# Edge loop of a graph network: a group's messages made ahead of spot one-hots, weights and pick one-hots

## What was changed

In VectorE's turn the call that makes the group's messages stands directly behind the addition to the totals. Before, it was the turn's last call, behind the spot one-hots of the next group, the weights and the pick one-hots. No instruction is added or taken away, and no other engine's program is changed.

```diff
--- before.py
+++ after.py
@@ -1922,12 +1922,12 @@
                     score_steps(g, m)
                     if value is not None:
                         add(g, m - 1, value)
+                    messages(g, m)
                     if more:
                         mark_spots(g, m + 1)
                     weigh(g, m)
                     if picks_on:
                         pick_places(g, m + 2)
-                    messages(g, m)
 
                 dve.sem_inc(messaged, RING)
                 dve.sem_inc(paired, 2)
```

## The computation

```python
def _L2_gnn_ref(x, edge_index, edge_weight, edge_attr, ...):
    src, dst = edge_index[0], edge_index[1]
    x_norm = _layernorm(x, ln_g, ln_b)
    q = x_norm @ Wq.T + bq
    k = x_norm @ Wk.T + bk
    v = x_norm @ Wv.T + bv
    dk = silu(edge_attr @ Wdk.T + bdk)
    dv = silu(edge_attr @ Wdv.T + bdv)
    attn = sum(q[dst] * k[src] * dk, axis=1)
    attn = silu(attn) * _cosine_cutoff(edge_weight)
    msg = v[src] * dv * attn[:, None]
    agg = segment_sum(msg, dst, num_segments=N)
    return x + agg @ Wo.T + bo
```

## Baseline

| | |
|---|---|
| time, median of 3 | 2036.98 us (2034.36 to 2037.82) |
| the profiled execution's own time | 2041.62 us |
| its span | 2039.9 us |
| PE busy | 1715.6 us (84%) |
| DVE busy | 1324.3 us (65%) |
| ACT busy | 849.0 us (42%) |
| POOL busy | 573.0 us (28%) |
| messages, L1908, x110 | 133.7 us, mean 1215 ns |
| gathers, L1734, x440 | 492.7 us, mean 1120 ns |

### Profiler output for the unedited kernel

One profiled execution on the slowest core, in us unless ns is written; L12 is line 12 of the kernel. 1 busy time (PEld: TensorE's weight loads), 2 busy tenths in 40 slices (PEclk: granted clock), 3 DMA queues, 4 the chain that ended last, 5 costly groups with the idle time before them and its releaser, 6 DMA issues. The chain is left out here.

```text
span 2039.9 us, 39338 instructions
## 1 busy us (share of the span) xinstructions
PE 1715.6 (84%) x8963; PEld 1021.2 (50%) x8964; DVE 1324.3 (65%) x3166; ACT 849.0 (42%) x1616; POOL 573.0 (28%) x542
## 2 busy tenths in 40 slices
PE   4666666599999879959949579999889999988998
PEld 2434444245655534435525346666546666655555
DVE  8877777434445421125788669999869999976323
ACT  2056666200012111113211158888758888865100
POOL 1000000001001000000011177777757777741000
PEclk8555555699999989979979889999989999999999
DMA  3000000794424463452211288888868788858300
GB/s 96 2 3 0 0 0 0 245 304 126 151 72 126 130 179 107 114 162 57 77 41 52 97 248 234 229 236 234 229 171 234 229 234 232 247 168 258 100 22 24
DMA packets 231584, 278.94 MB, mean 137 GB/s; under 512 B 79561, under 2 KB 194939, under 8 KB 231405
## 3 DMA queue, kind: packets, MB, share of 16 engines
q1 hardware_dynamic: 190157, 134.89, 22.9%
q0 software_dynamic: 41264, 142.11, 22.8%
HBM read 225.47 MB, written 51.43 MB: 136 GB/s over the span
## 5 line engine op out<-in xcount | busy, mean ns | idle before, releaser
L1734 POOL DMA_INDIRECT edge_kv<-kv,edges_src_row x440 | 492.7, 1120 | 149.0 <-issue 132.4
L1811 ACT ACTIVATE edge_d_kv<-edge_ps_d,third_d_scale 128x512 f32<-128x512 f32 x440 | 265.0, 682 | 10.2 <-PE edge_ps_d L1752 10.1
L1016 PE MATMUL layers_sums<-first_adj 128*128 128x512 f16 (+2 forms) x1200 | 232.3, 355 | 0.0
L1784 PE MATMUL edge_ps_m<-edge_message,edge_hot 128*128 128x256 f32 x880 | 221.6, 396 | 6.7
L1895 DVE SCALAR_TENSOR_TENSOR edge_prod<-edge_prod,edge_d_kv 128x256 f32<-128x256 f32 x440 | 186.2, 430 | 39.3 <-ACT edge_d_kv L1811 0.9
L650 ACT ACTIVATE first_adj<-build_part 128x1200 f32 x136 | 159.3, 1171 | 102.9 <-PE build_part L684 72.3
L1750 PE MATMUL edge_ps_d<-third_w_high,edge_attr 128*128 128x512 f16 x440 | 170.1, 387 | 17.7 <-issue 10.6
L1016 PEld LDWEIGHTS layers_sums<-first_adj 128*128 128x128 f16 x1200 | 117.8, 99 | 115.2 <-issue 8.6
L1784 PEld LDWEIGHTS edge_ps_m<-edge_message,edge_hot 128*128 128x128 f32 x880 | 154.9, 192 | 38.7 <-issue 0.3
L1751 PE MATMUL edge_ps_d<-third_w_low,edge_attr 128*128 128x512 f16 x440 | 169.8, 386 | 0.0
L1752 PE MATMUL edge_ps_d<-third_bias_parts,third_bias_row 128*128 128x512 f16 x440 | 169.5, 385 | 0.0
(11 more groups left out here) (340 smaller groups left out, 2493.9 us busy)
## 6 DMA issues: line engine op xcount, KB each, us to landing
adj_copy<-first_adj SPq DMA_DIRECT2D x5, 3200.0 KB
edge_dst_all<-dst_place SPq DMA_DIRECT2D x110, 128.0 KB
edge_attr<-attr_parts SPq DMA_DIRECT2D x440, 32.0 KB
first_tables<-attr_t POOLq DMA_DIRECT2D x32, 416.0 KB, 4.2
first_tables<-attr_t SPq DMA_DIRECT2D x64, 208.0 KB, 2.7
attr_parts<-first_tables SPq DMA_DIRECT2D x128, 104.0 KB, 2.5
ending_ring<-adj_copy SPq DMA_DIRECT2D x4, 3200.0 KB
edge_kv<-kv,edges_src_row POOLq DMA_INDIRECT x440
```

Source lines behind the costliest of these rows:

```text
L1016: last = nc.tensor.matmul(sums[:, g % 2, h, 0:width(c)], parts(p, s)[:, part * D + h * P:part * D + (h + 1) * P], matrix(p, c, s), start=( ...
L1734: nc.gpsimd.indirect_dma_start(kv[:, step % (RING * G), :], None, io["kv"], bass.IndirectOffsetOnAxis(ap=src_row[:, step:step + 1], axis=0 ...
L1784: last = nc.tensor.matmul(to, hot[:, m % 2 * G + k, :], message[:, m % 2 * G + k, :], start=(k == 0), stop=True, skip_group_check=True)
L1811: nc.scalar.activation(d_kv[:, m % 2 * G + k, :], ps_d[:, k, :], ACT.Silu, scale=d_scale[:, 0:1]).then_inc(activated, 1)
```

## Expected

The prediction took the loop between ScalarE and VectorE to bound the edge loop's turn: 0.62 us later on about 100 of 110 turns, +62 us, forecast 2098 us, range 2076 to 2113 us.

## On the chip

Change in run time: +3.2%.

The kernel with the change takes 2103.76 us (median of 4 executions, 2099.12 to 2104.37) against 2037.4 us for the kernel before beside it: a ratio of 1.0321, 95% interval 1.0302 to 1.0339. It is 3.2% slower. The span of the profiled execution grew from 2039.9 to 2102.3 us. That is 62.4 us where the medians differ by 66.4 us: the profiled execution of the kernel before took 2041.62 us, 4.2 us above its median.

What follows compares the result with a forecast made beforehand.

Steps and rivals of the forecast that it cites:

- the loop between ScalarE and VectorE: In the edge loop, ScalarE's in-order work, the scores and the next addition were taken to close each 5.62 us turn.
- The delay per turn: Weights put back by about 1.15 us, with 0.67 us of slack less the hand-over, start ScalarE's hot scalings 0.62 us later.
- the hand-over from the weights to the hot scalings: From VectorE's weights to ScalarE's scalings: weights ending at about 1602.56 let the scalings start at about 1602.70.
- The number of turns that pay: In the edge loop, about 100 of 110 turns pay the 0.62 us, +62 us in all.
- the pause at the border of two passes of the unrolled loop: Edge loop's stall of 1450 to 1500, VectorE busy 29.46 of 50 us, was to absorb the delay.
- The other side: POOL's gathers or PE set the 5.62 us; messages release gathers and scatter 1.1 us sooner: about 2030 us; faster, 0.04.

## Review

### Why the prediction came out right, and which of its sizes were off

**The main cause.** The messages' multiplication, 1.22 us on VectorE, went in front of the small multiplication that makes the edge weights (0.16 us), and ScalarE's hot scalings (the scaling of the spot one-hots by the weights) need these weights. ScalarE works in order: gate, copy of the sums, four hot scalings, four activations. VectorE's scores need the activations, and the next addition and the next gate need the scores. So a late weight goes once around this loop in every turn, and the turn grew from 5.62 to 6.29 us. The kernel went from 2037.4 to 2103.76 us, a ratio of 1.0321 (interval 1.0302 to 1.0339). With the weights alone put back in front of the early messages the kernel took 2038.16 us against 2039.18 us before, ratio 0.9999 (0.9986 to 1.0011).

The six orders of the same instructions, by how far the weights' end stands behind the start of the addition in one turn of each trace:

| order behind the addition | weights end after, us | ScalarE idle before the hot scalings, us | median turn, us | time, us |
|---|---|---|---|---|
| weights, messages, spots, picks | 0.76 | none | 5.61 | 2038.16 |
| spots, weights, picks, messages (before) | 0.88 | none | 5.62 | 2037.4 and 2039.18 |
| spots, picks, weights, messages | 1.14 | none | 5.61 | 2037.87 |
| messages, weights, spots, picks | 1.68 | 0.25 | 5.96 | 2067.45 |
| messages, spots, weights, picks (the change) | 2.03 | 0.58 | 6.29 | 2103.76 |
| messages, spots, picks, weights | 2.28 | 0.78 | 6.56 | 2130.17 |

Up to about 1.3 us (worked out as the scalings' start at 1.55 us less the hand-over of 0.21 us) the delay is free, as at 1.14 us; beyond that it counts in full: from 1.68 to 2.03 us the turn grows by 0.33 us for 0.35 us of delay, from 2.03 to 2.28 us by 0.27 us for 0.25 us. ScalarE's idle time grows by about 0.1 us less than the turn does, since the scalings' record overlaps the copy's by 0.10 us when they follow without a wait (copy from 1601.37 to 1602.18, scalings from 1602.08).

**What sets the turn.** The forecast read the loop between ScalarE and VectorE as the limit, though TensorE was busy for about 49 of 50 us in most windows of the loop before and GpSimd for about 39 us, as here (PE, PEld, DVE, ACT, POOL busy, granted clock, DMA share, GB/s):

```profile
1600.00:1650.00 50.00, 49.00 (x259) 30.47 (x258) 46.37 (x133) 40.73 (x91) 39.64 (x35) 1.00 0.80 228
```

The orders above bear this out for every turn beyond 5.62 us: TensorE's and GpSimd's programs are the same in all of them. The two halves of the turn do too. From the start of the addition to the start of the activations it takes 2.72 us before and 3.42 us with the change; from there to the next addition it takes 2.90 us (1603.25 to 1606.15) and 2.89 us (1607.13 to 1610.02). So the growth lies in the half in which the scalings wait. In the kernel before this ring has no wait for TensorE or GpSimd either in the turn shown: the activations end at 1605.65 us, the last score follows, and the addition follows it.

```profile
1605.68 0.43 DVE L1895 SCALAR_TENSOR_TENSOR edge_prod<-edge_prod,edge_d_kv 128x256 f32<-128x256 f32 x1
```

Whether another engine would hold the turn just below 5.62 us wasn't tried. The weights made earlier than before gained nothing, which fits, as ScalarE is then held by its own copy. The Trainium skill (Perfetto Trace Analysis, Identifying the Most-Contended Engine) says that matmul busy share is no good measure of how near TensorE is to its limit, and names the busy share of weight loads beside it. The trace agrees: weight loads were busy for 30.47 of 50 us in the row above, and the order of instructions on another engine set the time.

**The delay per turn.** Forecast was 0.62 us, measured is 0.67 us. The weights moved by 1.15 us, exactly as forecast (0.88 to 2.03 us behind the addition). The step that was too small is the hand-over from the weights to the hot scalings: taken as 0.14 us, measured 0.21 us (1605.74 to 1605.95). The scalings so start 0.69 us later, and the turn shown grows by as much (5.62 to 6.31 us).

**The number of turns that pay.** Forecast was 0.62 us times 100 turns, 62 us (on 2036.98 us this makes 2099 us, where the forecast had 2098 us). The 100 was a round guess. Measured by the medians, the kernel lost 66.4 us, which is 99 turns of 0.67 us; against the 2039.18 us of the kernel before beside the experiments it is 64.6 us, or 96 turns. So the number was right within a few turns, and the 4 us that the forecast lacks are in the main its 0.05 us per turn.

The traces show two places where turns don't pay. One is the pause at the border of two passes of the unrolled loop, which the forecast saw: the two turns there took 18.03 and 12.68 us before and take 18.11 and 11.28 us now. The other it missed. Near the end of the loop VectorE's pick one-hots wait in the kernel before for the row of destinations, and one turn takes 9.95 us where the matching one now takes 6.27 us:

```profile
1790.67 0.35 DVE L1867 TENSOR_SCALAR edge_pick<-edge_dst_all,all_partition 128x512 f16<-128x512 f16 x1 [3.29 <-DMA edge_dst_all<-dst_place]
...
1796.43 0.48 DVE L1916 SCALAR_TENSOR_TENSOR third_total<-third_total,edges_same,edge_ps_m 128x256 f32 x1 [1.70 <-PE edge_ps_m L1784]
```

These lines are from the timeline of the kernel before; with the change no such wait is left. Its size differs from trace to trace, though, even among kernels of the same time: from 1400 us on these waits are 3.3 us in all in the kernel before, 2.9 us with the weights first and 1.4 us with the pick one-hots ahead of the weights. From the first to the last addition the three take 640.1, 636.4 and 634.0 us. Against the 702.0 us of the change this is 61.9, 65.6 and 68.0 us, or 92, 98 and 101 turns of 0.67 us. One trace of each can't fix the number more closely.

**The other side.** The way to another result was that GpSimd or TensorE set the turn, and that messages made 1.1 us earlier would then release the gathers and the scatter sooner. Earlier messages with punctual weights took 2038.16 us: no gain. In the turn of the kernel before that starts at 1600.53 us the messages ended 2.50 us behind the addition, but the pick one-hots ahead of them took 0.56 us there. In most turns they take 0.35 us, as in the next one of the kernel before:

```profile
1606.15 0.48 DVE L1916 SCALAR_TENSOR_TENSOR third_total<-third_total,edges_same,edge_ps_m 128x256 f32 x1
...
1607.22 1.22 DVE L1908 TENSOR_TENSOR edge_message<-edge_kv,edge_d_kv 128x1024 f32<-128x1024 f32 x1
...
1608.83 1.97 PE L1784 MATMUL edge_ps_m<-edge_message,edge_hot 128*128 128x256 f32 x8
```

Here the messages end 2.29 us behind the addition and the scatter's products start 2.68 us behind it. With the change the messages end at 1.62 us (1605.33 against 1603.71), and the scatter starts at 2.78 us, held by the hot matrices:

```profile
1606.49 2.00 PE L1784 MATMUL edge_ps_m<-edge_message,edge_hot 128*128 128x256 f32 x8 [0.33 <-ACT edge_hot L1827]
```

So the messages come 0.67 us earlier, not 1.1 us, and the scatter comes 0.10 us later, in a turn that is 0.67 us longer.

### What to carry to other kernels

When instructions of an in-order engine change places, ask for each one that moves back who waits for it and how long that engine can still be busy without it; here 0.16 us of work moved back by 1.15 us cost 66 us of 2037 us. In this kernel the small instruction that feeds another engine's in-order chain goes first, and the long one whose reader, the scatter, waits for that chain anyway goes behind it. Read the slack as the distance from its end to the start of its reader, less the hand-over seen where the reader really waits, and multiply only what exceeds it by the turns that have no longer pause of their own.

### What was not expected of the hardware

GpSimd's gathers have longer records beside the messages' multiplication. Between 1220 and 1440 us of the kernel after, the 36 gathers that overlap it take 1.84 us in the mean and the 105 others 1.05 us. In the kernel before one shows plainly; first its multiplication, then the gathers:

```profile
1300.10 1.20 DVE L1908 TENSOR_TENSOR edge_message<-edge_kv,edge_d_kv 128x1024 f32<-128x1024 f32 x1
```

```profile
1299.07 1.01 POOL L1734 DMA_INDIRECT edge_kv<-kv,edges_src_row  x1 [0.30 <-issue]
1300.39 1.80 POOL L1734 DMA_INDIRECT edge_kv<-kv,edges_src_row  x1 [0.30 <-issue]
```

The gather that starts inside the multiplication ends 0.89 us behind its end (1302.19 against 1301.30), and in five of the six kernels this distance is 0.87 to 0.90 us for nearly every such gather between 1220 and 1440 us, whatever its start. In the sixth, with the weights last, only three gathers start inside a multiplication there (0.89, 0.93 and 1.22 us). It doesn't depend on the group's border either: the next long one (1305.58, 2.02 us) is the third gather behind this one, with four gathers in a group. It looks as if the multiplication held the gather up. No run here isolates that, and it set no time in these kernels. The Trainium skill (SBUF — State Buffer, Who interferes with whom) says that a VectorE instruction with two SBUF inputs contends with a GpSimd instruction that reads SBUF, and that the port pair the two share is an exclusive lock. These records agree with that as far as they go; that reading SBUF is what holds the gather up, no run here shows.
